# Two transposes instead of three for a core's own tile, and a first norm that computes out of PSUM

### Which function is being tuned?

```python
def _gn(v, G=32, eps=1e-05):                      # v: (32, 32, 32, 192)
    g = v.reshape(B_, H_, W_, G, C_ // G)
    m = jnp.mean(g, axis=(1, 2, 4), keepdims=True)
    s = jnp.var(g, axis=(1, 2, 4), keepdims=True)
    return ((g - m) / jnp.sqrt(s + eps)).reshape(v.shape)

x = x + _L0_conv_ref(_gn(x), ...)   # 4 experts: fc1 (192 -> 48), gelu, top 2 of 4 mixed, fc2 (48 -> 192)
x = x + _L1_conv_ref(_gn(x), ...)   # W1 (192 -> 768), spikes over 32 steps, W2 (768 -> 192), spikes
```

### What does the change do?

The third transpose of the own tile is dropped. Group 1 now holds channels 64 to 127 in partitions 0 to 63 and channels 128 to 191 in partitions 64 to 127, and the low part is computed from the upper half into the lower one. In the first norm only the means are copied to SBUF (`gmean1`, in place of `gstat1`); the square multiplies the means in PSUM with the copy, the variance adds the mean squares in PSUM to the square, and it is the variance that now releases the bank. Square and variance move from slot 7 to slot 6, right behind the copy, and the bound moves from slot 8 to slot 7. The rows of the group mask on the host follow the new order of channels.

```diff
@@ own_transposes (TensorE)
                 nc.tensor.transpose(misc_ps[:, 0:P], x1[:, 0, 0:P], ident[:])
-                nc.tensor.transpose(misc_ps[:, P:2 * P], x1[:, 0, C - P:C], ident[:])
-                nc.tensor.transpose(misc_ps[0:TAIL, P:2 * P], x1[:, 0, P:C], ident[:]).then_inc(x1T_written, 1)
+                nc.tensor.transpose(misc_ps[:, P:2 * P], x1[:, 0, C - P:C], ident[:]).then_inc(x1T_written, 1)
@@ read_groups1 and what follows (vector engine)
-                nc.vector.tensor_copy(gstat1[:], gn1_out.rearrange("p (g k) -> p g k", g=2))\
-                    .then_inc(gn1_read, 1)
-
-            def mean_square1(i):
-                dve.wait_ge(gn1_read, i + 1)
-                land("square1", nc.vector.tensor_tensor(square1[:], gstat1[:, :, 0], gstat1[:, :, 0], ALU.mult))
+                means = gn1_out.rearrange("p (g k) -> p g k", g=2)[:, :, 0]
+                land("gmean1", nc.vector.tensor_copy(gmean1[:], means))
+
+            def mean_square1():
+                need("gmean1")
+                means = gn1_out.rearrange("p (g k) -> p g k", g=2)[:, :, 0]
+                land("square1", nc.vector.tensor_tensor(square1[:], means, gmean1[:], ALU.mult))
 
             def minus_variance1():
                 need("square1")
-                land("var1", nc.vector.scalar_tensor_tensor(var1[:], gstat1[:, :, 1], -GN_EPS, square1[:], ALU.add,
-                                                            ALU.add))
-
-            def bounded_variance1():
-                need("var1")
+                nc.vector.scalar_tensor_tensor(var1[:], gn1_out.rearrange("p (g k) -> p g k", g=2)[:, :, 1], -GN_EPS,
+                                               square1[:], ALU.add, ALU.add).then_inc(gn1_read, 1)
+
+            def bounded_variance1(i):
+                dve.wait_ge(gn1_read, i + 1)
                 nc.vector.tensor_scalar(var1[:], var1[:], -1.0, GN_EPS, ALU.mult, ALU.max).then_inc(var1_ready, 1)
@@ low (vector engine)
-                nc.vector.tensor_tensor(x1n[TAIL:P, 1, cols], values[TAIL:P, 1, cols],
-                                        x1n[TAIL:P, 1, cols].bitcast(F32), ALU.subtract).then_inc(lo_ready, 1)
+                nc.vector.tensor_tensor(x1n[0:P - TAIL, 1, cols], values[P - TAIL:P, 1, cols],
+                                        x1n[P - TAIL:P, 1, cols].bitcast(F32), ALU.subtract).then_inc(lo_ready, 1)
@@ the vector engine's slots
                     if norm:
                         if slot == 6:
                             read_groups1(i + 2)
+                            mean_square1()
+                            minus_variance1()
                         elif slot == 7:
-                            mean_square1(i + 2)
-                    if norm:
-                        if slot == 7:
-                            minus_variance1()
-                        elif slot == 8:
-                            bounded_variance1()
+                            bounded_variance1(i + 2)
@@ inverse_root1 (GpSimd)
-                nc.gpsimd.tensor_tensor(shift1[:], gstat1[:, :, 0], rstd1[:], ALU.mult).then_inc(rstd1_ready, 1)
+                nc.gpsimd.tensor_tensor(shift1[:], gmean1[:], rstd1[:], ALU.mult).then_inc(rstd1_ready, 1)
@@ group mask (host)
-    mask[C:] = mask[P:C]
+    mask[P:] = mask[C - P:C].copy()
```

More of the change, by code:

```diff
@@ L148, in spiking_moe_kernel @@
         stat1 = sb("stat1", [CUT, 2, 2])
-        gstat1 = sb("gstat1", [CUT, 2, 2])
+        gmean1 = sb("gmean1", [CUT, 2])
         square1 = sb("square1", [CUT, 2])
```

### What did one profiled run look like?

How to read it: one execution, slowest core, us unless ns; L and a number is a source line. 1 busy time by engine, 2 the same in 40 slices (tenths; PEclk the granted TensorE clock), 3 DMA queues, 4 the chain that set the end, 5 groups by cost and what they waited for, 6 DMA issues and landing times.

```text
span 571.4 us, 12333 instructions; the slowest of 8 cores (568.4 to 571.4 us)
## 1 busy us (share of the span) xinstructions
PE 554.4 (97%) x3850; PEld 543.6 (95%) x3850; DVE 516.2 (90%) x1699; ACT 368.2 (64%) x929; POOL 317.4 (56%) x496
## 2 busy tenths in 40 slices
PE   7998999999999999999999999999999999999995
PEld 6888999999999999999999999999999999999895
DVE  4777699999999999999999999999999999979776
ACT  2578775757767675766767576776757677674641
POOL 4357664566755455675545567654556765455620
PEclk8999899999999999999999999999999999999998
DMA  8933133434133343413234331323434232121000
GB/s 193 290 116 111 39 109 112 124 112 123 42 105 94 111 126 112 125 48 108 83 111 126 112 124 60 104 75 111 124 112 126 77 91 72 56 70 64 9 8 21
DMA packets 15852, 56.18 MB, mean 98 GB/s; under 512 B 2759, under 2 KB 8268, under 8 KB 12812
## 3 DMA queue, kind: packets, MB, share of 16 engines
q1 hardware_dynamic: 15788, 55.40, 32.8%
HBM read 52.25 MB, written 3.15 MB: 97 GB/s over the span
## 4 chain that ended last, share of the span: by engine, by line
PE 91%; issue 4%; DVE 1%; ACT 1%; POOL 1%; POOLq 1%; DVEq 0%
PE f_ps L385 16%; PE f_ps L386 15%; PE f_ps L345 14%; PE f_ps L347 14%; PE lif_ps L431 9%; PE lif_ps L449 8%; PE t_ps L371 5%; PE t_ps L372 5%; PE misc_ps L396 2%; PE f_ps L431 2%; PE misc_ps L405 1%; PE misc_ps L406 1%; PE misc_ps L407 1%; POOL mixed L987 1%; POOLq L947 1%
## 5 line engine op out<-in xcount | busy, mean ns | idle before, releaser
L987 POOL TENSOR_TENSOR mixed<-gelu,mixed 128x192 f32<-128x192 f32 x256 | 138.4, 573 | 19.8 <-DVE mixed L806 19.8
L345 PE MATMUL f_ps<-fc_w,xT 96*128 96x196 f32 x512 | 128.1, 331 | 3.7 <-ACT gelu L521 3.7
L385 PE MATMUL f_ps<-fc_main,hT_main 128*128 128x192 f32 x512 | 129.1, 333 | 0.7 <-DVE x L819 0.3
L971 POOL TENSOR_TENSOR rstd<-var,minus_half 128x2 f32<-128x2 f32 x32 | 22.4, 700 | 190.0 <-DVE var L737 190.0
L347 PE MATMUL f_ps<-fc_w,xT 97*128 97x196 f32 x512 | 127.6, 330 | 0.0
L386 PE MATMUL f_ps<-fc_tail,hT_tail 68*128 68x192 f32 x512 | 125.2, 325 | 0.0
L345 PEld LDWEIGHTS f_ps<-fc_w,xT 96*128 96x128 f32 x512 | 89.4, 190 | 4.6 <-ACT gelu L521 4.6
L347 PEld LDWEIGHTS f_ps<-fc_w,xT 97*128 97x128 f32 x512 | 91.5, 190 | 0.0
L386 PEld LDWEIGHTS f_ps<-fc_tail,hT_tail 68*128 68x128 f32 x512 | 90.4, 190 | 0.0
L385 PEld LDWEIGHTS f_ps<-fc_main,hT_main 128*128 128x128 f32 x512 | 83.7, 190 | 4.0 <-issue 3.4
L819 DVE TENSOR_TENSOR x<-f_ps,xs 128x384 f32<-128x384 f32 x128 | 70.3, 549 | 18.1 <-PE f_ps L386 18.1
(11 more groups left out here) (106 smaller groups left out, 1135.9 us busy)
## 6 DMA issues: line engine op xcount, KB each, us to landing
xs<-x_rows SPq DMA_DIRECT2D x32, 768.0 KB, 6.0
xT<-x_cols SPq DMA_DIRECT2D x31, 768.0 KB, 8.2
out<-result SPq DMA_DIRECT2D x32, 96.0 KB, 5.9
xT<-x_cols SPq DMA_DIRECT2D x2, 384.0 KB, 6.0
w_raw<-w_t SPq DMA_DIRECT2D x1, 576.0 KB, 16.6
u<-w_t SPq DMA_DIRECT2D x1, 384.0 KB, 14.6
u<-w_t SPq DMA_DIRECT2D x2, 192.0 KB, 15.8
fc_w<-fc_cat SPq DMA_DIRECT2D x2, 73.5 KB
```

Source lines behind the costliest of these rows:

```text
L345: nc.tensor.matmul(f1_out[p % 2][:, a, :], cols[0:CUT, 0, tile], fc1_w[0:CUT, 0, :], start=True, stop=False)
L385: nc.tensor.matmul(f2_out[p % 2][:, a, :], hT_main[:, tile], fc2_main[:], start=True, stop=False)
L987: last = nc.gpsimd.tensor_tensor(mixed[i % 2][:, j, 0:C].rearrange("p (e u) -> p e u", e=E), gelu[i % 2][:, j, :].rearrange("p (e u) -> p ...
```

### What were the times without the change?

| what | value |
|---|---|
| median of 3 runs | 576.67 us (574.81 to 628.64) |
| profiled execution, its own time | 573.29 us |
| its span, slowest core | 571.4 us (cores 568.4 to 571.4) |
| granted TensorE clock, mean | 0.989 |
| TensorE busy | 554.4 us, 97% |
| vector engine busy | 516.2 us, 90% |
| ScalarE busy | 368.2 us, 64% |
| GpSimd busy | 317.4 us, 56% |
| chain that ended last | PE 91%, issue 4%, DVE, ACT, POOL and POOLq 1% each |

### What did the forecast say?

TensorE was taken to bound the kernel where the change acts. From about 576 us, less 3.5 us for the dropped transpose and nothing for the faster norm, it predicted 572.5 us, range 569 to 576.5.

### Faster or slower?

The kernel needs nearly the same time, 0.26% less.

The changed kernel takes 573.42 us (median of 17 runs, 571.94 to 591.38), the kernel before 574.94 us (17 runs, 573.16 to 662.87). The ratio is 0.9974, with a 95% interval of 0.9963 to 0.9985: 1.5 us less, clear of the noise, and less than half of the 3.5 us that the dropped transpose was to give. The three runs of the kernel before at 628.64 us and above and the one of the changed kernel at 591.38 us are disturbed ones and are left out of the ratio.

A forecast was written before the change was run, and what follows sets the result against it.

The forecast's parts named there:

- the 3.5 us of the sum: Whole predicted gain on TensorE's path from the dropped transpose: 0.11 us x 32 images = 3.5 us.
- TensorE bounds the kernel here, as it is busy in all 16.00 us of a stretch: From 300 to 316 us TensorE is always busy, so time removed from its stream should come off the kernel's time.
- The transpose costs 0.11 us in the stream: On TensorE the removed transpose shows 0.27 us but overlaps; its cost is the distance of starts, 0.11 us.
- Times 32, all on the path: The dropped transpose's 0.11 us on TensorE counts in all 32 images, 3.5 us, the whole gain on the path.
- Square and variance get faster and that is worth nothing: First norm on the vector engine: reading PSUM may save about 0.5 us an image, worth nothing as TensorE never waited.
- The later release of the bank is just in time: Bank released after the variance, near 298.65, held likelier; otherwise 0.3 us stalls in 16 iterations cost 4.8 us, about 577 us.

### Why was the prediction right in its range and wrong in its mechanism?

The time was forecast at 572.5 us, range 569 to 576.5, no change beyond 2%; measured were 573.42 us, against 574.94 us for the kernel before, ratio 0.9974 (0.9963 to 0.9985). The gain of 1.5 us is under half of the 3.5 us of the sum. That the forecast still came within 1 us is luck in part: it started from 576 us, 1.1 us above what the kernel before took, and took off 2 us too much. Its range also held the case of no gain at all.

In what follows a stretch is the time from the first transpose of one own tile to that of the next image. Two kinds take turns, one with the products with `W1`, one with those with `W2`. All lengths are means over 11 stretches of each kind on 8 cores, unless said otherwise.

**Main cause.** The period of this pipeline is set by the vector engine and GpSimd, which make each other wait, and not by TensorE. TensorE already waited for them before the change, about 0.16 us in a stretch with `W1` and 0.23 us in one with `W2`, by what slack gave back: with slack made on the vector engine (a later place for the first `W1` product and one of four statistics passes left out), the kernel before went from 16.985 and 16.199 us a stretch to 16.829 and 15.97 us, and from 575.09 to 570.66 us. The dropped transpose only lengthened these waits. In every stretch with `W2` its 0.11 us was lost altogether (16.199 us before, 16.198 after). With the slack in both kernels the change was worth its 0.11 us in each stretch, and 3.9 us in all (570.66 and 566.75 us). That TensorE waits for the vector engine is shown by these runs. That GpSimd is behind it rests on the traces, where the vector engine's operations end right behind GpSimd's, and on one run in which a change to GpSimd's work alone moved both kinds of stretch (to 17.48 and 16.52 us); no run took away the wait for GpSimd by itself.

**"TensorE bounds the kernel here, as it is busy in all 16.00 us of a stretch": this step failed.** The busy share could not show it. A transpose's record lasts 0.27 us and the next may start after 0.11 us, so a wait of up to 0.16 us leaves no idle time. It shows in the distance of starts, from the last transpose of the mixed tiles to the fc2 pair that needs the bank which the vector engine empties: 0.27 us before the change, 0.37 us after, 0.11 us with slack. The weight loads were a better sign: busy 15.77 and 15.67 us in two windows of 16 us (300 to 316, 316 to 332) of the kernel before, 15.94 and 15.91 us in the same windows once it had slack. The first of these numbers stood in the very row from which the 16.00 us was taken. The Trainium skill ("Perfetto Trace Analysis", section "Identifying the Most-Contended Engine") says that the matmul busy share is no good measure of how close TensorE is to its limit and points to that of the weight loads; these windows agree.

**"The transpose costs 0.11 us in the stream": right.** With slack the changed kernel's stretches were 0.10 to 0.11 us shorter. **"Times 32, all on the path": wrong.** With the transposes alone, norm unchanged, the stretches took 16.94 and 16.20 us and the kernel 573.23 us against 574.38 us, ratio 0.9978 (0.9967 to 0.9989): 1.15 us. The full 0.11 us came through only in a few stretches at either end of the run.

**"Square and variance get faster and that is worth nothing": the first half right, the second wrong.** The square went from 417 to 155 ns and the variance from 413 to 156 ns. With the norm alone the kernel took 573.53 us against 574.38 us, ratio 0.9985 (0.9972 to 0.9997), and the stretches with `W1` fell from 16.985 to 16.912 us on average, 39 of 88 of them to about 16.84 us. In these GpSimd's mixes, the weighted sums of the experts' outputs, ended 0.12 us earlier than in the other 49. The bound, the last small step of the norm, had also moved to an earlier slot. In 48 of the 88 such stretches of the kernel before it took 0.50 us, behind the last mix, and the low part, for which the `W1` product waits, started 0.24 us later for it (17.00 us a stretch, 16.96 us in the other 40). So the gain belongs to the new norm as a whole; how much of it is the new slot's, no run separates. In the stretches with `W2` the new norm's gain was taken back at once: there an add came 0.3 us earlier, then waited 0.3 us longer for GpSimd (0.88 us instead of 0.58).

**"The later release of the bank is just in time": right.** In a stretch with `W1` the variance ended at 299.61 and the next user of the bank started at 299.81, without a gap. With the norm alone, which has this release, the kernel did not get slower.

The two parts alone gave ratios of 0.9978 and 0.9985, both at once 0.9974, with intervals that overlap. Summed over eleven `W1` stretches, the transposes alone gave 0.5 us and the norm alone 0.8 us, but both at once 0.7 us, not the sum. That fits one gate at which both parts meet, the vector engine's low part behind GpSimd's mixes.

### What carries over to other kernels?

- Before an engine with overlapping operations is taken for the limit, compare the distance of starts at each handover with that of the same pair of operations where nothing can hold it up. A gap of 0.27 us where 0.11 us is possible is a wait, even if the row says 100% busy.
- Where the vector engine and GpSimd run at once, the price of an operation is what it meets. A shorter or earlier operation may only wait longer for the same one, and a lighter GpSimd can make the kernel slower.
- To find out whether a saving is lost to another engine, give that engine slack in the kernel with the saving and in the one without, and compare the pair.

### What did the runs show of the hardware?

In these traces operations of the vector engine with two inputs in SBUF, and the bound (a `tensor_scalar` on the same 96 x 2 numbers as the square), often ended only behind GpSimd's operation under way; those with an input in PSUM did not wait. The square of 96 x 2 numbers takes 417 ns on average from SBUF. In 30 of its 32 cases GpSimd was busy when it started, and it ended 0.01 to 0.03 us behind GpSimd's operation. With one input in PSUM it takes 155 ns in each of 32 cases (shortest 155, longest 156). The residual add, with one input in PSUM, took 0.53 to 0.56 us in all 128 cases of the changed kernel, in 124 of which GpSimd was busy when it started. The bound, 0.15 us where it met nothing, took 1.01 us when an addition of 1.0 us on GpSimd had started 0.01 us ahead of it.

GpSimd waits, too: its small product of 128 x 2 numbers takes 0.19 us in some stretches, and 0.42 us where an add of the vector engine of 0.35 us started 0.01 us behind it, so that it ended 0.06 us behind that add. The Trainium skill ("SBUF — State Buffer", section "Who interferes with whom") describes an exclusive lock on a port pair that vector engine and GpSimd share, held for a whole instruction, which operations with two SBUF inputs and `tensor_scalar` in its two-port modes need; these durations agree.

Leaving out an eighth of GpSimd's mix made the kernel 1.8% slower (584.52 us against 574.38 us), since the next, longer GpSimd operation, an addition of 1.0 us, moved ahead of vector operations that had met a mix of 0.5 us or nothing there.
